# Self-attention units over four row groups, grouped first maxima, and stores by two engines in one fused decoder kernel

## The chip, the cores and the metric

The kernel runs on one core of a Trainium2 chip. The metric is the device time of one execution in microseconds. A lower time is better.

## The reference

The reference is a chain of two layers on x of shape (2, 512, 128), each a gated cross-attention block and a gated mixture of experts, with a layer norm ahead of each of the four. The part that the change touches is the self-attention of the third block:

```python
x = x * 0.1
nx = _ln(x, g_ln1, b_ln1)
q = _heads(nx @ W_sq + b_sq, B)      # NH = 16 heads of HD = 8
k = _heads(nx @ W_sk + b_sk, B)
v = _heads(nx @ W_sv + b_sv, B)
s = jnp.einsum('bhqd,bhkd->bhqk', q, k) * SCALE
p = jax.nn.softmax(s, axis=-1)
so = _merge(jnp.einsum('bhqk,bhkd->bhqd', p, v), B) @ W_so + b_so
x = x + so
```

There are 2 batches of 512 tokens, so 32 score matrices of 512 x 512. Ahead of it stand the first block and an 8-expert layer, behind it a cross-attention to 77 context rows, a feed-forward layer and a 24-expert layer.

## The kernel before, in words

All engines are programmed by hand, each with its own instruction list, and joined by semaphores. Each engine takes its list in order; so do SyncE's (SP's) transfers.

The self-attention has 8 **units** (UNITS): unit u is batch u // 4 and a group of 4 heads. A unit has 4 **steps** (`st`, 32 in all), one for each tile of 128 keys. The scores are computed twice. First, for the maxima, a **row tile** is 128 queries of one head against all 512 keys: TensorE multiplies it into one bank of PSUM (`score_row_tile`, line 1704) and VectorE takes the row maximum (`row_max`, line 1298). A unit has 16 row tiles (MU). Then the scores are computed transposed, keys by queries, two heads at a time (`score_pair`, line 1729), with the row maximum taken off inside the product, ScalarE takes the exponential of 1024 columns at once (line 808), and `values` (line 1743) multiplies it with the values of four heads on four column groups.

For products in bfloat16 with enough precision, keys and queries are split into three bfloat16 parts (`split` on GpSimd, lines 587 to 589). Parts of all head dimensions must come to lie on 72 partitions, so each part goes through DRAM: SP stores them to k_d and q_d (`store_keys`, line 425, `store_queries`, line 431, three copies of each query part) and loads them back as K9 and Q9 (`load_packed`, lines 444 and 446). The maxima, transposed by TensorE (`max_transpose`, line 1493), negated by ScalarE (`negate_max`, line 766) and split by GpSimd into three parts (lines 598 to 601), go by three transfers into rows 72 to 74 of Q9 (`load_max`, line 456), where the score product takes them off.

Before the first step there is a **lead-in**: layer norm, projections (`project_heads`, line 1679, `project_values`, line 1670), evacuation by ScalarE (lines 772 and 773), splitting, stores and loads. While the parts travel, TensorE computes the 16 row tiles of unit 0 from the float32 keys `kf` and queries that are masked to one head (`first_row_tile`, line 1712), and 12 more from the loaded parts; `LEAD = 28` row tiles are done before step 0. In every step that follows four more row tiles stand, as long as there are any, so that the maxima of a unit are there one unit ahead. Row tiles, transposed maxima and transposed outputs share a ring of three PSUM banks (`RING`, `ring_order`, `ring_free`); a bank is written again only after its reader is done.

The order around the steps, on TensorE:

```python
score_pair(2 * st)
row_tiles(n + 0, 2)
score_pair(2 * st + 1)
row_tiles(n + 2, 1)
if st % TB == 1 and st // TB + 1 < UNITS:
    max_transpose(st // TB + 1)
values(st - 1)
row_tiles(n + 3, 1)
```

Fillers (`spin`, line 1497) are products whose result nobody reads.

Of the kernel before, what the change touches and what calls it, by code (L numbers as in the profile page):

```python
# [44 lines left out]
LEAD = 28  # L45
# [7 lines left out]
ATTN0_STEP = 27  # L53
BIAS_BANK = (5, 4, 6, 7, 5, 4, 6, 7)
# [22 lines left out]
def flamingo_kernel(nc, a, out):  # L77
    ctx = ExitStack()
    with ctx:
# [25 lines left out]
        def r1(start, n, parts=P):  # L105
# [28 lines left out]
        qmask = [r1(at, 512) for at in (16384, 16896, 23552, 24064)]  # L134
        krest = r1(19456, 512)
# [80 lines left out]
        mneg = sb("mneg", [MU, P])  # L216
        mparts = R0[0:MU, 4096:4096 + UNITS * 3 * P // 2].bitcast(BF16).rearrange("p (u i c) -> p u i c", u=UNITS, i=3)
# [28 lines left out]
        q_d = nc.dram_tensor("q_d", (B, HG, 3, 3, 32, SEQ), BF16).ap()  # L246
        k_d = nc.dram_tensor("k_d", (B, HG, 3, 32, SEQ), BF16).ap()
# [9 lines left out]
        zeroed, y0_zeroed, sent_ready = sem("zeroed"), sem("y0_zeroed"), sem("sent_ready")  # L257
        ln_stats, ln_std, ln_out, ln_tp, xT_ready = (
# [21 lines left out]
        qk_mm, v_mm, qk_ready, q_parts, k_parts, v_ready = (  # L280
            sem("qk_mm"), sem("v_mm"), sem("qk_ready"), sem("q_parts"), sem("k_parts"), sem("v_ready"))
        part_wr = sems("part_wr", 2)
# [3 lines left out]
            sem("s1_mm"), sem("s1_max"), sem("max_tp"), sem("max_neg"), sem("max_parts"))  # L286
        s2_mm, s2_exp, pv_mm, oT_ready, o_tp, o_norm = (
# [57 lines left out]
        K_0, Q_0, K_1, Q_1, V_1 = 1, 3, 7, 8, 9  # L345
        masked = (2, 4, 5, 6)

        ring_order = [("row", n) for n in range(MU + 2)] + [("max", 0)] + [("row", n) for n in range(MU + 2, LEAD)]  # L350
        for st in range(TB * UNITS + 1):
            ring_order += [("row", n) for n in range(LEAD + 4 * st, LEAD + 4 * st + 3) if n < MU * UNITS]
            if st % TB == 1 and st // TB + 1 < UNITS:
                ring_order.append(("max", st // TB + 1))
# [6 lines left out]
            ring_order += [("row", n) for n in range(LEAD + 4 * st + 3, LEAD + 4 * st + 4) if n < MU * UNITS]  # L361
        ring_use = {use: i for i, use in enumerate(ring_order)}
        ring_bank = lambda kind, k: RING[ring_use[kind, k] % 3]
        row = lambda v: v.rearrange("(a d) -> a d", a=1)
# [4 lines left out]
        def _(sp):  # L369
# [52 lines left out]
            def store_keys(b, hg):  # L422
# [11 lines left out]
            def load_packed(b, hg):  # L434
# [4 lines left out]
                elif hg == 0:  # L439
                    sp.wait_ge(part_wr[1], 64 * (HG - 1) * (b + 1))  # L440
# [19 lines left out]
            for hg in (1, 0, 2, 3):  # L460
                store_keys(0, hg)
# [1687 lines left out]
```

## Time and profile before

| what | us |
|---|---|
| three timed runs | 425.45, 428.9, 434.55; median 428.9 |
| span of the profiled execution, first to last instruction | 422.2 |
| PE busy in the span | 374.8 (89%) |
| DVE (VectorE) busy | 265.5 (63%) |
| ACT (ScalarE) busy | 204.3 (48%) |
| POOL (GpSimd) busy | 119.6 (28%) |

The profile is of one execution. Its own device time is not among the timed runs; its span leaves out what lies ahead of the first and behind the last instruction. Times inside it are microseconds from the span's start. PE is TensorE's matmul stream, PEld its weight loads; a matmul in float32 stands in the trace as two rows; SPq is SyncE issuing transfers. Busy shares are means over the whole span and say little of one stage.

### The profile page before, as it was taken

The numbers are of one execution on the slowest core, as the hardware profiler recorded it, in microseconds if no ns is written. First come the engines' busy times: TensorE is split into PE (matmuls) and PEld (weight loads), VectorE is DVE, ScalarE is ACT, GpSimd is POOL, SyncE is SP. The second block draws the span as 40 slices with busy tenths as digits, with TensorE's granted clock in tenths as the row PEclk, the third lists the DMA queues.
The fourth block names the chain that finished last, engine by engine and source line by source line (L and its number), as shares of the span: only waits on it lengthen the run. The fifth ranks groups of instructions, "written<-read, shape, count | busy, mean of one in ns | idle before, by whom it ended". The sixth has DMA issues, their size and how long they took to land.

```text
span 422.2 us, 7074 instructions
## 1 busy us (share of the span) xinstructions
PE 374.8 (89%) x2658; PEld 214.9 (51%) x2658; DVE 265.5 (63%) x682; ACT 204.3 (48%) x326; POOL 119.6 (28%) x160
## 2 busy tenths in 40 slices
PE   7799899899898899999998899986997899889960
PEld 2577548794344223232322576553575424577960
DVE  5536772232889888988833787536369666874427
ACT  4231512320324676776688497663825444655300
POOL 4210178753233537001110000020000056562351
PEclk9999599999999999999999999999999999899995
DMA  5499711414066564000000000002999877331242
GB/s 117 117 112 290 256 50 43 133 43 124 10 142 190 138 170 113 2 3 1 4 1 2 0 2 0 2 0 88 383 326 292 264 237 235 123 106 39 54 98 53
DMA packets 35877, 46.03 MB, mean 109 GB/s; under 512 B 4778, under 2 KB 21682, under 8 KB 35844
## 3 DMA queue, kind: packets, MB, share of 16 engines
q1 hardware_dynamic: 33156, 38.57, 32.7%
q0 software_dynamic: 2688, 7.02, 5.9%
q8 instruction: 21, 0.34, 0.4%
q14 instruction: 12, 0.10, 0.1%
HBM read 31.67 MB, written 13.78 MB: 108 GB/s over the span
## 4 chain that ended last, share of the span: by engine, by line
PE 44%; DVE 14%; DMA 9%; ACT 6%; issue 5%; POOL 3%; SPq 2%; DVEq 0%; POOLq 0%; ACTq 0%
PE ps L1743 7%; PE ps L1493 6%; PE ps L1729 6%; PE ps L1704 5%; PE ps L2042 4%; PE ps L2071 3%; PE ps L1848 2%; DMA R<-h_d,srow 2%; PE ps L1662 2%; PE ps L1857 2%; PE ps L1648 2%; DVE st L1027 1%; ACT R L843 1%; PE ps L1992 1%; DMA y_d<-R 1%
## 5 line engine op out<-in xcount | busy, mean ns | idle before, releaser
L1298 DVE TENSOR_REDUCE early<-ps 128x1 f32<-128x512 f32 x128 | 81.4, 685 | 9.9 <-PE ps L1704 6.6
L808 ACT ACTIVATE R<-ps 128x1024 f32<-128x1024 f32 x64 | 62.5, 1019 | 20.9 <-PE ps L1729 20.0
L1493 PE MATMUL ps<-ident,R 128*77 128x128 f32 (+1 forms) x216 | 33.0, 287 | 7.6 <-DVE R L1083 1.8
L1704 PE MATMUL ps<-R 72*128 72x512 bf16 x112 | 38.1, 381 | 0.9 <-DVE early L1298 0.8
L1493 PEld LDWEIGHTS ps<-ident,R 128*77 128x77 f32 (+1 forms) x216 | 24.8, 148 | 26.9 <-issue 9.9
L1729 PE MATMUL ps<-R 75*128 75x512 bf16 x128 | 37.4, 379 | 1.1 <-DMA R<-R 1.0
L652 POOL DMA_INDIRECT R<-h_d,srow x16 | 16.8, 1048 | 70.8 <-DMA h_d<-ff 63.9
L1743 PE MATMUL ps<-R,vaug 128*9 128x512 f32 x256 | 33.5, 595 | 0.6 <-ACT R L808 0.6
L1497 PE MATMUL ps<-early,ones_b 128*128 128x512 bf16 (+1 forms) x102 | 27.6, 418 | 1.6 <-POOL ident L524 1.6
L1704 PEld LDWEIGHTS ps<-R 72*128 72x128 bf16 x112 | 10.8, 96 | 31.5 <-DVE early L1298 20.9
L569 POOL DMA_INDIRECT disp_d<-R,srow x16 | 16.3, 1018 | 30.8 <-DVE srow L1203 26.2
L1848 PE MATMUL ps<-R 128*128 128x308 f32 x64 | 19.3, 427 | 1.8 <-DVE R L1361 1.8
L598 POOL CAST R<-mneg 16x128 bf16<-16x128 f32 x8 | 2.2, 279 | 65.3 <-ACT mneg L766 65.3
L2042 PE MATMUL ps<-R 128*128 128x264 bf16 x144 | 18.8, 292 | 2.0 <-ACT R L929 1.7
L843 ACT COPY R<-ps 77x512 f32<-77x512 f32 x32 | 16.9, 579 | 7.2 <-PE ps L1493 7.2
L1729 PEld LDWEIGHTS ps<-R 75*128 75x128 bf16 x128 | 12.1, 98 | 13.7 <-ACT R L808 2.8
L1358 DVE TENSOR_REDUCE small<-ps 128x8 f32<-128x616 f32 x16 | 12.8, 799 | 8.5 <-PE ps L1848 8.4
L687 ACT ACTIVATE std<-var_eps 128x4 f32<-128x4 f32 (+1 forms) x12 | 2.5, 205 | 32.1 <-DVE var_eps L1036 32.1
L2042 PEld LDWEIGHTS ps<-R 128*128 128x128 bf16 x144 | 14.4, 103 | 6.8 <-ACT R L929 2.2
L1264 DVE TENSOR_SCALAR R<-ps,vcol 128x256 f32<-128x256 f32 x16 | 7.0, 479 | 17.2 <-PE ps L1648 17.2
L582 POOL DMA_INDIRECT y_d<-R x16 | 15.6, 972 | 7.6 <-DVE R L1269 3.9
L1992 PE MATMUL ps<-R 128*32 128x512 f32 x144 | 16.5, 595 | 1.3 <-ACT R L900 0.8
(341 smaller groups left out, 729.9 us busy)
## 6 DMA issues: line engine op xcount, KB each, us to landing
R<-in_L_ffn_W_dram SPq DMA_DIRECT2D x1, 6144.0 KB, 19.6
h_d<-R SPq DMA_DIRECT2D x12, 256.0 KB, 3.4
q_d<-R SPq DMA_DIRECT2D x24, 96.0 KB, 1.9
R<-k_d SPq DMA_DIRECT2D x24, 96.0 KB
R<-q_d SPq DMA_DIRECT2D x8, 288.0 KB
R<-in_L_ffn_w_dram SPq DMA_DIRECT2D x1, 2048.0 KB, 18.1
h_d<-ff SPq DMA_DIRECT2D x6, 256.0 KB, 2.8
disp_d<-R SPq DMA_DIRECT2D x1, 1032.0 KB, 13.4
```

The costliest lines, as they stand in the source:

```text
L652: g.indirect_dma_start(got1[q % 4][:, k, :], None, h1_d[0:(blk + 1) * QUADS * P, :], bass.IndirectOffsetOnAxis(ap=growh[:, k, t:t + 1], ax ...
L808: s.activation(probs[idx % 4], ps[:, 2 * (idx % 2):2 * (idx % 2) + 2, :].rearrange("p b t -> p (b t)"), ACT.Exp, scale=QK_SCALE).then_inc( ...
L843: s.copy(PT[t // TB][:, h:h + 4, (t % TB) * P:(t % TB + 1) * P], ps[0:J, 4 + j, :].rearrange("p (h q) -> p h q", h=4)).then_inc(c_PT, 1)
L1298: v.tensor_reduce(mcol[:, u, col:col + 1], bank(ring_bank("row", n)), AX.X, ALU.max).then_inc(s1_max, 1)
L1493: return m.transpose(dst, src, ident[0:k, 0:k])
L1497: m.matmul(ps[:, at, 0:columns], ones_b[:, :], zeros[:, 0:columns // 2].bitcast(BF16), start=True, stop=True)
L1704: m.matmul(bank(ring_bank("row", n)), Q9[0:KQ, b, h, t * P:(t + 1) * P], K9[0:KQ, b, h, :], start=True, stop=True).then_inc(s1_mm, 1)
L1729: ins = m.matmul(bank(2 * (idx % 2) + j), K9[0:KM, b, h, kt * P:(kt + 1) * P], Q9[0:KM, b, h, :], start=True, stop=True)
L1743: ins = m.matmul(ps[32 * hh:32 * hh + HD + 1, 6, :], vaug[:, b * TB + kt, 4 * hg + hh, :], probs[(2 * st + hh // 2) % 4][:, (hh % 2) * SEQ ...
L1848: ins = m.matmul(ps[:, 2 * (un % 2) + j, 0:4 * J], qcT[:, t * P:(t + 1) * P], kbd[:, t // TB, h:h + 4, :].rearrange("p h j -> p (h j)"), s ...
L1992: ins = m.matmul(ps[32 * j:32 * j + 32, W1_BANKS[i % 3], :], slots1T[:, M1 * e + 32 * blk:M1 * e + 32 * blk + 32], W1[:, e, :], start=True ...
L2042: ins = m.matmul(ps[:, chunk_bank(4 * gr + f) + half, 0:CG // 2], hparts[(2 * gr + b) % 6][:, part, f * P:(f + 1) * P], slot1h[gr + TB * b ...
```

## The change

The four parts of it:

- **Units over four row groups.** A unit's four heads are now one of each group of 32 partitions (heads j, 4 + j, 8 + j, 12 + j). A mask now keeps every fourth partition of all 128, so that a row tile of one head is a product over 32 rows, and three or four such products of different heads use different row groups of the array.
- **First maxima in groups.** The 16 row tiles of unit 0 and three of unit 1 are made in six groups (`GROUPS`, `row_group`), each into three or four banks, with one reduction per group (`group_maxima`). `LEAD` is 19 now; steps 0 to 4 have five row tiles, later ones four. The query and the value projection of batch 1 move into steps 1 and 3 (`QUERY_STEP`, `VALUE_STEP`).
- **Stores of 32 partitions by two engines.** Query parts are stored once and copied by the load's source; ScalarE issues the stores of two of the four groups of batch 0 and the load of unit 0's queries. ScalarE makes the second parts by a cast, GpSimd the subtractions; GpSimd also scales the layer norm of batch 1 and adds the value bias.
- **First step's maxima by products.** The maxima are split into parts before they are transposed (by VectorE for unit 0, by GpSimd for the others), in bfloat16, into one 48 x 128 tile. Step 0 takes them off by 16 small products; later units load them with one transfer instead of three. `max_transpose` moves from the second step of a unit to the third, behind the values.

The diff, cut to its core:

```diff
-LEAD = 28
+GROUPS = ((0, 4, 0), (4, 3, 5), (7, 3, 0), (10, 3, 5), (13, 3, 0), (16, 3, 5))
+LEAD = 19
+QUERY_STEP, VALUE_STEP = 1, 3
...
-        q_d = nc.dram_tensor("q_d", (B, HG, 3, 3, 32, SEQ), BF16).ap()
-        k_d = nc.dram_tensor("k_d", (B, HG, 3, 32, SEQ), BF16).ap()
+        q_d = nc.dram_tensor("q_d", (B, 3, 32, HG, SEQ), BF16).ap()
+        k_d = nc.dram_tensor("k_d", (B, 3, 32, HG, SEQ), BF16).ap()
...
+        def store_part(eng, b, hg, d, parts, done):
+            rows, cols = slice(32 * hg, 32 * hg + 32), slice(b * SEQ, (b + 1) * SEQ)
+            eng.dma_start(d[b, :, :, hg, :].rearrange("i k t -> k i t"), parts[rows, :, cols]).then_inc(done, 16)
+        def load_queries(eng, b, hg):
+            eng.wait_ge(q_wr, 16 * HG * (b + 1))
+            src = q_d[b].rearrange("i (d j) g t -> j (i d) (g t)", j=4)[hg]
+            eng.dma_start(Q9[0:KQ, b, 4 * hg:4 * hg + 4, :].rearrange("r h t -> r (h t)"),
+                          src.unsqueeze(1).to_broadcast([3 * HD, 3, HG * SEQ])).then_inc(ld_qk[hg], 16)
...
+            def load_keys(b, hg):
+                sp.wait_ge(k_wr, 16 * HG * (b + 1))
...
+                src = k_d[b].rearrange("i (d j) g t -> j d i (g t)", j=4)[hg]
+                for i in range(3):
+                    sp.dma_start(K9[24 * i:24 * i + 24, b, 4 * hg:4 * hg + 4, :].rearrange("r h t -> r (h t)"),
+                                 src).then_inc(ld_qk[hg], 16)
...
-                for i in range(3):
-                    sp.dma_start(Q9[KQ + i:KQ + 1 + i, b, 4 * hg:4 * hg + 4, :].rearrange("p h (t q) -> p (h t) q", q=P),
-                                 mparts[:, u, i, :]).then_inc(ld_max[u % 2], 16)
+                sp.dma_start(Q9[KQ:KM, b, 4 * hg:4 * hg + 4, :].rearrange("p h (t q) -> p (h t) q", q=P),
+                             mneg[:, u, :]).then_inc(ld_max[u % 2], 16)
...
+            sp.wait_ge(x2_ready, T)
+            wait_split(sp, "k2", 0)
+            for hg in (0, 1):
+                store_part(sp, 0, hg, k_d, kparts, k_wr)
+            wait_split(sp, "q2", 0)
+            for hg in (0, 1):
+                store_part(sp, 0, hg, q_d, qparts, q_wr)
+            load_keys(0, 0)
+            load_packed(0, 1)
+            load_max(0)
+            load_packed(0, 2)
+            load_packed(0, 3)
...
+            s.copy(kparts[:, 1, 0:SEQ], krest).then_inc(qk_ready, 1)
+            wait_copied(act, "qf", 0)
+            s.activation(qmask[1], qf[:, 0:SEQ], ACT.Copy, scale=hmask[:, 0, 1:2]).then_inc(qk_ready, 1)
+            wait_split(act, "qrest", 0)
+            s.copy(qparts[:, 1, 0:SEQ], qrest).then_inc(qk_ready, 1)
...
+            for hg in (2, 3):
+                store_part(act, 0, hg, k_d, kparts, k_wr)
+            copy_values(0)
...
+            for hg in (2, 3):
+                store_part(act, 0, hg, q_d, qparts, q_wr)
+            s.activation(tmp8[0:1, 0:1], ident[0:1, 0:1], ACT.Exp)
+            load_queries(act, 0, 0)
+            evac_xT(2, V_LN1, [1], 4)
             negate_max(0)
...
+            group_maxima(0)
+            scale_factors(2, 1, again=True, ready=scales_ready)
+            for i in range(1, NGR - 1):
+                group_maxima(i)
...
+            def row_group(i):
+                first, count, at = GROUPS[i]
...
+                elif i >= 2:
+                    pe.wait_ge(s1_max, i - 1)
+                for k in range(count):
+                    u, r = (first + k) // MU, (first + k) % MU
+                    t, rows = r // 4, slice(32 * (r % 4), 32 * (r % 4) + 32)
+                    ins = m.matmul(bank(at + k), qmask[u][rows, t * P:(t + 1) * P], kf[rows, 0:SEQ],
+                                   start=True, stop=True)
...
+                if st == 0:
+                    for j in range(2):
+                        h = 2 * pair + j
+                        m.matmul(bank(2 * pair + j), K9[0:KQ, b, h, 0:P], Q9[0:KQ, b, h, :], start=True, stop=False)
+                    for j in range(2):
+                        h = 2 * pair + j
+                        for t in range(TB):
+                            at = TB * h + t
+                            ins = m.matmul(ps[:, 2 * pair + j, t * P:(t + 1) * P], tile_row_b[:, at:at + 1].to_broadcast([3 * MU, P]),
+                                           mneg[:, 0, :], start=False, stop=(t == TB - 1))
```

The next rows are the order of TensorE's list in the lead-in, before: L1679 projects keys and queries, L1670 values, L1712 is a first row tile, L1704 a row tile from loaded parts, L1493 a transpose (early holds the maxima, xn the normed tokens), L1497 a filler.

```order
L1679 MATMUL ps<-xT,wx_qk 128x512 x2
L1670 MATMUL ps<-wx,xT 128x128 x4
L1712 MATMUL ps<-attnT,R 128x512 x16
L1704 MATMUL ps<-R 128x512 x2
L1493 MATMUL ps<-ident,early 16x128
L1493 MATMUL ps<-ident,xn 128x128 x4
L1704 MATMUL ps<-R 128x512 x2
L1679 MATMUL ps<-xT,wx_qk 128x512
```

And now, on the same engine and place (L1767 projects keys and queries, L1758 values, L1815 is a product of a group, L1577 a transpose, L1825 the max product, L1581 a filler):

```order
L1815 MATMUL ps<-attnT,R 128x512 x7
L1581 MATMUL ps<-early,ones_b 128x512
L1815 MATMUL ps<-attnT,R 128x512 x3
L1758 MATMUL ps<-wx,xT 128x128 x4
L1581 MATMUL ps<-early,ones_b 128x512
L1815 MATMUL ps<-attnT,R 128x512 x3
L1577 MATMUL ps<-ident,xn 128x128 x4
L1815 MATMUL ps<-attnT,R 128x512 x3
L1767 MATMUL ps<-xT,wx_qk 128x512
L1825 MATMUL ps<-ident_b,mparts 48x128
```

The row tiles from loaded parts are gone from the lead-in, the value projection stands between groups, and of batch 1 only the keys are projected ahead of the max product.

In GpSimd's list, before, the parts of unit 0's maxima (L598 to L601) stand ahead of the splits of batch 1's keys and queries (L587 to L589, attnT and attn hold them), and L609, the value bias, behind:

```order
L598 CAST R<-mneg 16x128
L599 TENSOR_TENSOR mneg<-mneg,R 16x128
L600 CAST R<-mneg 16x128
L601 TENSOR_TENSOR R<-mneg,R 16x128
L587 TENSOR_TENSOR attnT<-attnT,R 128x512
L588 CAST R<-attnT 128x512
L589 TENSOR_TENSOR R<-attnT,R 128x512
L587 TENSOR_TENSOR attn<-attn,R 128x512
L588 CAST R<-attn 128x512
L589 TENSOR_TENSOR R<-attn,R 128x512
L609 TENSOR_TENSOR vaug<-vaug,bias 128x64x8
```

Now, on the same engine (L631 is the value bias, L639 to L642 the splits of batch 1, L650 to L653 the parts of unit 1's maxima):

```order
L631 TENSOR_TENSOR vaug<-vaug,bias 128x64x8
L639 TENSOR_TENSOR attnT<-attnT,R 128x512
L640 CAST R<-attnT 128x512
L642 TENSOR_TENSOR R<-attnT,R 128x512
L639 TENSOR_TENSOR attn<-attn,R 128x512
L640 CAST R<-attn 128x512
L642 TENSOR_TENSOR R<-attn,R 128x512
L650 CAST mparts<-early 128x16
L651 TENSOR_TENSOR mrest<-early,mparts 128x16
L652 CAST mparts<-mrest 128x16
L653 TENSOR_TENSOR mparts<-mrest,mparts 128x16
```

Unit 1's parts stand behind the split of the queries of batch 1, which are now projected in step 1; unit 0's parts are no longer on this engine.

## Rows read from the trace of the kernel before

**Rows 1.** Chain of waits that ended last, from 126 us: start us, us, what.
```profile
126.94 2.77 DMA q_d<-R
...
134.24 4.28 DMA R<-R
...
138.65 0.59 PE ps L1729 x2
...
151.44 0.98 PE ps L1743 x8
...
163.47 0.98 PE ps L1743 x8
...
211.57 0.98 PE ps L1743 x8
...
213.94 0.97 PE ps L1743 x8
```

**Rows 2.** Timeline of 104 to 151 us: start us, us, engine, line, operation, out<-in, count.
```profile
110.97 1.98 PE L1679 MATMUL ps<-xT,wx_qk 128*128 128x512 f32 x4
...
115.69 14.00 PE L1712 MATMUL ps<-attnT,R 128*128 128x512 f32 x32 [1.84 <-ACT R L778]
...
133.56 0.69 ACT L772 ACTIVATE attnT<-ps,vcol 128x512 f32<-128x512 f32 x1 [1.47 <-PE ps L1679]
...
134.90 1.16 POOL L587 TENSOR_TENSOR attnT<-attnT,R 128x512 f32<-128x512 f32 x1 [2.08 <-ACT R L773]
...
140.95 1.19 POOL L609 TENSOR_TENSOR vaug<-vaug,bias 128x512 f32<-128x512 f32 x1
...
143.36 0.28 POOL L598 CAST R<-mneg 16x128 bf16<-16x128 f32 x1 [1.22 <-ACT mneg L766]
...
147.15 2.54 DVE L1298 TENSOR_REDUCE early<-ps 128x1 f32<-128x512 f32 x4 [0.28 <-PE ps L1704]
...
148.25 0.38 PE L1704 MATMUL ps<-R 72*128 72x512 bf16 x1
...
149.76 0.60 PE L1729 MATMUL ps<-R 75*128 75x512 bf16 x2
```

**Rows 3.** The page's costliest groups: busy us, mean ns of one, idle before, releaser.
```profile
L1298 DVE TENSOR_REDUCE early<-ps 128x1 f32<-128x512 f32 x128 | 81.4, 685 | 9.9 <-PE ps L1704 6.6
...
L1358 DVE TENSOR_REDUCE small<-ps 128x8 f32<-128x616 f32 x16 | 12.8, 799 | 8.5 <-PE ps L1848 8.4
...
L1264 DVE TENSOR_SCALAR R<-ps,vcol 128x256 f32<-128x256 f32 x16 | 7.0, 479 | 17.2 <-PE ps L1648 17.2
```

**Rows 4.** The page's head and its clock line, 40 slices of 10.6 us.
```profile
span 422.2 us, 7074 instructions
...
PEclk9999599999999999999999999999999999899995
```

**Rows 5.** What writes or reads q_d: time from issue to landing.
```profile
DMA to landing us min/median/max: 1.7/1.9/3.5
```

**Rows 6.** Windows: from:to, length, busy of engines, clock, DMA share, GB/s.
```profile
106.50:107.00 0.50, 0.50 (x4) 0.25 (x3) 0.50 (x4) 0.00 (x0) 0.00 (x0) 1.00 0.15 38
...
155.00:156.00 1.00, 1.00 (x11) 0.31 (x4) 0.44 (x2) 0.74 (x1) 0.85 (x3) 1.00 0.82 205
156.00:157.00 1.00, 1.00 (x7) 0.39 (x4) 1.00 (x2) 0.69 (x1) 0.92 (x3) 1.00 0.85 180
```

**Rows 7.** Timeline of 178 to 187 us.
```profile
178.32 0.27 PE L1493 MATMUL ps<-ident,early 128*16 128x128 f32 x1
...
179.93 2.54 DVE L1298 TENSOR_REDUCE early<-ps 128x1 f32<-128x512 f32 x4 [0.56 <-PE ps L1704]
...
182.32 0.66 PE L1493 MATMUL ps<-ident,R 128*128 128x128 f32 x4
```

**Rows 8.** DMA issues of 179 to 187 us: count, KB each, median us to landing.
```profile
R<-R SPq DMA_DIRECT2D x3, 4.0 KB, 1.7
```

**Rows 9.** Timeline of TensorE, 32 to 56 us.
```profile
42.12 1.96 PE L1580 MATMUL ps<-wg,xT 128*128 128x8 f32 x16
```

More of the change, by code:

```diff
@@ L341, in flamingo_kernel, with rows_of @@
         chunk_bank = lambda c: 2 * (c % 2) if c < 4 * (NG - 1) else 2 * (c % 4 % 3)
-        K_0, Q_0, K_1, Q_1, V_1 = 1, 3, 7, 8, 9
-        masked = (2, 4, 5, 6)
-        ring_order = [("row", n) for n in range(MU + 2)] + [("max", 0)] + [("row", n) for n in range(MU + 2, LEAD)]
+        def rows_of(st):
+            count = 5 if st < 5 else 4
+            first = LEAD + 4 * st + min(st, 5)
+            return [n for n in range(first, first + count) if n < MU * UNITS]
+        ring_order = []
         for st in range(TB * UNITS + 1):
-            ring_order += [("row", n) for n in range(LEAD + 4 * st, LEAD + 4 * st + 3) if n < MU * UNITS]
-            if st % TB == 1 and st // TB + 1 < UNITS:
+            rows = rows_of(st)
+            ring_order += [("row", n) for n in rows[:-1]]
+            if st % TB == 2 and st // TB + 1 < UNITS:
                 ring_order.append(("max", st // TB + 1))
@@ L360, in flamingo_kernel @@
                 ring_order.append(("sum", 0))
-            ring_order += [("row", n) for n in range(LEAD + 4 * st + 3, LEAD + 4 * st + 4) if n < MU * UNITS]
+            if st == QUERY_STEP:
+                ring_order.append(("q", 1))
+            if st == VALUE_STEP:
+                ring_order.append(("v", 1))
+            ring_order += [("row", n) for n in rows[-1:]]
         ring_use = {use: i for i, use in enumerate(ring_order)}
         ring_bank = lambda kind, k: RING[ring_use[kind, k] % 3]
+        NGR = len(GROUPS)
+        max_bank = lambda u: ring_bank("max", u) if u else 3
+        value_bank = lambda b: ring_bank("v", 1) if b else 3
+        project_bank = lambda b, n: (6, 7, 4, ring_bank("q", 1))[2 * b + n]
+        by_heads = lambda v: v.rearrange("p (h t) -> p h t", t=TB)
+        maxima = lambda u: mcol[:, u, :].rearrange("p (t h) -> p h t", t=TB)
         row = lambda v: v.rearrange("(a d) -> a d", a=1)
@@ new lines, in _ @@
+            value_bias(0)
+            split(kf, kparts, "k", 1)
+            split(qf, qparts, "q", 1)
+            for u in range(1, UNITS):
+                pool.wait_ge(s1_max, NGR + MU * (u + 1) - LEAD)
+                pool.wait_ge(max_tp, u)
+                me.link(g.tensor_copy(by_heads(mparts[:, 0, :]), maxima(u)))
+                me.link(g.tensor_tensor(by_heads(mrest[:, :]), maxima(u), by_heads(mparts[:, 0, :]), ALU.subtract))
+                me.link(g.tensor_copy(mparts[:, 1, :], mrest[:, :]))
+                g.tensor_tensor(mparts[:, 2, :], mrest[:, :], mparts[:, 1, :], ALU.subtract).then_inc(max_parts, 1)
+                if u == 1:
+                    value_bias(1)
```

373 lines of the change are left out of this document (201 added, 172 removed).

## Prediction

> **What bounds the kernel now.** I read four views in this order. The chain that ended last comes first [rows 1]. In the lead-in of the first self-attention stage it runs through transfers: a store of queries to q_d at 126.94 that took 2.77 us, then R<-R at 134.24 (the maxima, line 456), 4.28 us, and only then the first score pair (line 1729) at 138.65. From there on it is TensorE alone, one group of value products (line 1743) after the other. So this part has two pieces: a lead-in from the projections at 110.97 [rows 2] to 138.65, 27.7 us, ended by transfers; and 32 steps. Four of them take 163.47 - 151.44 = 12.03 us; one to which nothing is added takes 2.82 (VectorE's 2.54 us for four maxima and 0.28 of waiting for TensorE [rows 2]). From step 25 on there are no row tiles left, and a step takes 213.94 - 211.57 = 2.37 us or less.
>
> The timeline [rows 2] shows what the engines do. In the lead-in TensorE computes 16 row tiles in float32 over 128 rows, 14.00 us or 0.86 us each; VectorE takes the maximum of each, 0.685 us by itself [rows 3], 0.635 in a series. GpSimd splits a batch of keys or queries in 3.0 us (two splits from 134.90 to 140.95). The costliest groups [rows 3] and the page's head [rows 4] give the single prices and the clock.
>
> **The change, part by part.** Clock times are this trace's. Its span is 422.2 us [rows 4]; the three timed runs have the median 428.9 (425.45 to 434.55), which I take for the profiled execution's own time as well (6.7 us lie around the span). The sum is subtracted from it.
>
> *Lead-in, computing.* The second projection ends at 112.95 (110.97 + 1.98); the first masked queries need it and an evacuation of 0.7: 113.7. A group of three or four row tiles lies on different 32-row groups of the array. No row shows products over row groups; the nearest are four value products on four column groups, which end in 0.98 us [rows 1], against 0.86 for one tile alone. Bounds: 0.98 and 4 x 0.86 = 3.44. I take 1.0, as width and type are the same. The Trainium skill, TensorEngine Tiling (Array Packing), Key Properties, says that tiles of the array load and multiply independently of each other; by that the group costs the 1.0 of the sum, and no run here shows it for row groups.
>
> Group maxima: 685 ns for 512 elements and 799 for 616 [rows 3] give 1.1 ns an element, so up to 2.4 us for four tiles and 1.8 for three; 0.635 a tile is the other end, 1.9. I take 2.3 and 1.75. VectorE: 113.7 + 1.15 + 2.3 = 117.2; scale factors 0.4, 117.6; groups 1 to 4, 7.0, 124.6; four part operations of 0.2, 125.4; product and negation 0.5. The maxima are there at **126.0**, where now they land at 138.5 (134.24 + 4.28).
>
> *Lead-in, transfers.* GpSimd makes only subtractions (1.16 us) now, two tensors in turn, and ScalarE the casts between: keys are split at about 118.1, queries at 119.2. The key stores go at once. Two of the query stores stand on ScalarE behind the copied values: group 2 waits for the first maxima (117.2), values follow (near 119.3), copy 0.6, so these stores go at 120.0 and 120.5. At the median of 1.9 us or the 2.8 of the chain's store [rows 1, 5] the queries are in DRAM at 122.4 to 123.3, against 129.7 now. The first step needs unit 0, and TensorE right behind the first pair unit 1 (row tile 19): 1152 KB. Loads of this kind ran at 180 to 205 GB/s [rows 6], so at 200 they take 5.8 us from the first byte at 122.6, to 128.4. But the source of a key load now has 8 rows outermost, not 24. Bounds by rows: not slower than now, or in proportion to the transfer into three partitions, which crept at 38 GB/s [rows 6], some 100 for eight. I take 135: 576/135 + 576/200 = 7.1 us, 129.7, landed 130.2, and unit 0 at 128.3. The Trainium skill, DMA: Bandwidth & Descriptors, Why a DMA increments its semaphore by 16 and not by 1, has the rule that speaks against this part: a transfer is spread over the largest number of engines up to 16 that divides the outermost counts of both sides, here 8 instead of 12 for keys and 3 for the maxima; by it keys run at two thirds of their rate, and unit 1 lands 1.4 us later than by the old one. The 15% share of the three-partition transfer, near 3 of 16, agrees [rows 6].
>
> So the first pair moves from 138.65 to **128.3**: 10.3 us.
>
> *Given back in steps 0 to 3.* Only 19 row tiles are done ahead instead of 28, two projections of batch 1 move into the steps, and step 0 adds its maxima by 16 small products. Pair 0: 0.43 + 8 x 0.08 = 1.1 (a product of 128 columns costs between 0.055, a quarter of the 0.22 by which two products of 512, 0.60, exceed one, 0.38 [rows 2], and 0.165, a transpose [rows 7]). Row tile 19 waits for unit 1 until 130.3. Then VectorE paces: its maxima at 0.635 let row tile 27 go at 135.4; values 0.98, 136.4; query projection 0.99, 137.4. ScalarE evacuates it twice, 1.3 us as at 133.56: 138.7. GpSimd splits it, 3.0: 141.8, and only then makes the parts of unit 1's maxima, which stand behind in its queue: four operations, now 0.28 us and more with 128 columns [rows 2]; with 16 columns between 0.8 and 1.6 together, I take 1.1: 142.9. TensorE comes to the max product of step 2 at 140.8 and waits **2.1 us**; behind it stand a row tile and all of step 3, and VectorE and ScalarE wait for those. Step 3: two pairs 0.87, five row tiles 1.1, values 0.98, value projection 0.9, latency: 4.1. Step 4 starts at 147.0, now at 149.76 [rows 2]: **2.8 us** of the 10.3 are left.
>
> *Later.* Step 4 has a fifth row tile, 5 x 0.635 = 3.18 on VectorE against 2.82: +0.4. Step 25 has row tiles where it has none now: +0.5. Six max products in bfloat16 for transposes of 0.27 [rows 7]: -0.15 each, -0.9. In a steady step the unit's last maximum ends at 180.6 (179.93 + 0.69) and the product is due at 182.3 [rows 7]: 1.7 us for parts of 0.8 to 1.6, free, or late by 0.25 a unit with latencies. The maxima land 1.7 us after issue [rows 8], 2.3 after the product, with 3.5 until the next unit's pair: free. The last unit's product comes in a shorter step: +0.3. Sum +0.3. **2.8 - 0.3 = 2.5 us; 428.9 - 2.5 = 426.4.** Some 0.7 us that VectorE does more ahead of the experts' tiles (line 1264) is hidden by its 17.2 us of waiting for TensorE there [rows 3]; without that cover it would cost 0.7.
>
> **The rivals.**
> *A, the likeliest, as summed.* With its bounds (row tile 19 between 128.4 and 132, products -0.4 and +1.3, the parts at 1.6 in every unit +2.0) it lies between 422.5 and 430.5.
> *B, nothing waits.* First pair at 126.0, unit 1 there in time, so VectorE's queue is shorter (together -3.7), and no wait at the max product (-2.1): 420.6. For it: stores shrink from 1536 to 768 KB a batch. Against: the queries' split stands in GpSimd's queue ahead of the parts, and the loads are as many as before.
> *C, the row groups run one after the other.* 16 tiles of 0.86 from 113.7 with values and fillers, 1.6, end at 129.1; transposes, group 5 and the projection, 4.1, then the product: the first pair at 133.7, 5.4 later than in A, less the 0.7 that row tile 19 no longer waits: 431.1, slower than before by 2. It decides from the point where a group costs more than VectorE's 1.75 us. For it: no row shows row groups. Against: the column groups' 0.98.
> *D, the clock falls.* The granted clock was 0.5 of full speed (1.2 GHz, not 2.4) from 42 to 53 us [rows 4], after products of 8 columns at 42.12 [rows 9]; from 53 to 359 it was full. Now TensorE would wait 0.4 to 1 us before each group and 2.3 before pair 0. If the clock falls there for 6 to 20 us of work bound by TensorE, half of that is lost: +3 to +10, middle 433. It decides if the projection near 124 takes 2 us instead of 0.99. Against: the full clock through the waits around 138.
>
> **How the numbers follow.** A 0.58, B 0.18, C 0.12, D 0.12. About 2%, 8.6 us, is what a measurement of this kernel can tell from no change. Faster by more (under 420.3): half of B and A's far tail, 0.13. Slower by more (over 437.5): a third of D and C's tail, 0.05. Within: 0.82. The range takes A and C whole, most of B and the lower half of D: 419.8 to 433.5.
>
> **What would show it.** Right: row groups of about 1 us, group maxima of 1.75, the first pair near 128, TensorE idle some 2 us before step 2's max product with GpSimd as the releaser, step 4 near 147, units of 12 us after it. Wrong: groups of 2.6 us (C), a granted clock under 1.00 between 114 and 140 (D), row tile 19 without a wait (B), or a wait in every unit, at the max product or at the pair for its maxima.

## The result, and the profile after

The changed kernel took 434.6 us (median of 4, 432.1 to 436.7), the kernel before 428.7 in the same comparison (4, 425.5 to 434.6): ratio 1.019, interval 1.011 to 1.027. A second, longer comparison gave 432.6 (12 executions, 428.2 to 442.6) against 431.1 (23, 422.3 to 436.7), ratio 1.0065, interval 1.001 to 1.012. The ratios leave out executions far above the fastest of a kernel, so they are not quotients of the medians. Both intervals lie above 1, so the change costs something, by the two ratios 1.9 and 0.7 per cent; both are under the 2% which the prediction called the least that such a measurement can tell from no change. The forecast was 2.5 us less than the kernel before.

The page's head and clock line after; those of before are in [rows 4].

```profile
span 432.1 us, 7064 instructions
...
PEclk9998699899995879999999999999999999799995
```

There is a dip in the slices from 130 us on (5, 8, 7) that the line of before does not have. The timeline of TensorE after, through the lead-in and the first steps (columns as in [rows 2]; L1815 is a row group, L1825 the max product, L1838 and L1849 score pairs, L1801 row tiles, L1866 values, L1767 and L1758 projections):

```profile
111.59 1.98 PE L1767 MATMUL ps<-xT,wx_qk 128*128 128x512 f32 x4
114.50 1.14 PE L1815 MATMUL ps<-attnT,R 32*128 32x512 f32 x8 [0.93 <-ACT R L833]
116.33 1.13 PE L1815 MATMUL ps<-attnT,R 32*128 32x512 f32 x6 [0.69 <-ACT attn L814]
...
125.34 1.13 PE L1767 MATMUL ps<-xT,wx_qk 128*128 128x512 f32 x2 [0.52 <-ACT xT L725]
126.39 0.24 PE L1825 MATMUL ps<-ident_b,mparts 128*48 128x128 bf16 x1
129.61 1.00 PE L1838 MATMUL ps<-R 72*128 72x512 bf16 x2 [2.97 <-DMA R<-q_d]
130.54 1.03 PE L1843 MATMUL ps<-R,tile_row_b 48*128 48x128 bf16 x8
131.60 1.03 PE L1801 MATMUL ps<-R 72*128 72x512 bf16 x2
...
139.19 1.90 PE L1866 MATMUL ps<-R,vaug 128*9 128x512 f32 x8
141.02 2.08 PE L1767 MATMUL ps<-xT,wx_qk 128*128 128x512 f32 x2
...
143.31 0.60 PE L1849 MATMUL ps<-R 75*128 75x512 bf16 x2
...
148.65 0.24 PE L1825 MATMUL ps<-ident_b,mparts 128*48 128x128 bf16 x1 [1.97 <-POOL mparts L653]
...
153.36 2.08 PE L1758 MATMUL ps<-wx,xT 128*128 128x128 f32 x8
155.23 0.63 PE L1801 MATMUL ps<-R 72*128 72x512 bf16 x1
155.66 1.06 PE L1849 MATMUL ps<-R 75*128 75x512 bf16 x2
```

Read the durations first. The same projection takes 1.13 us at 125.34 and 2.08 at 141.02; two products of 512 columns take 0.60 at 143.31 and 1.06 at 155.66. The windows after say why (the clock is the column after the five engines, as in [rows 6]):

```profile
126.00:129.60 3.60, 0.63 (x3) 0.12 (x2) 1.71 (x2) 1.42 (x3) 1.30 (x2) 1.00 0.60 170
129.60:143.00 13.40, 13.36 (x44) 4.47 (x45) 5.75 (x9) 4.10 (x4) 1.61 (x2) 0.50 0.47 129
143.00:150.00 7.00, 4.71 (x25) 1.45 (x24) 4.03 (x7) 3.79 (x6) 3.69 (x7) 0.98 0.20 46
150.00:157.50 7.50, 7.50 (x28) 3.11 (x27) 3.51 (x6) 3.06 (x4) 1.20 (x1) 0.54 0.45 126
157.50:200.00 42.50, 42.50 (x247) 13.13 (x248) 38.13 (x65) 31.05 (x37) 11.92 (x25) 1.00 0.14 37
```

From 129.6 to 143.0 the granted clock is 0.50 (1.2 GHz), and TensorE is busy for 13.36 of 13.40 us while VectorE, which the forecast had as the pacer here, works for 5.75. From 150 to 157.5 it is low again. The first stretch stands behind the wait of 2.97 us ahead of the first pair, the second behind the wait of 1.97 us ahead of the max product.

VectorE's group maxima and GpSimd's list ahead of that max product, after:

```profile
115.71 2.29 DVE L1367 TENSOR_REDUCE early<-ps 128x4 f32<-128x2048 f32 x1 [1.18 <-PE ps L1815]
...
118.46 6.74 DVE L1367 TENSOR_REDUCE early<-ps 128x3 f32<-128x1536 f32 x4
```

```profile
144.54 1.15 POOL L639 TENSOR_TENSOR attn<-attn,R 128x512 f32<-128x512 f32 x1 [13.24 <-ACT R L820]
...
147.54 0.20 POOL L650 CAST mparts<-early 128x16 bf16<-128x16 f32 x1
...
148.38 0.22 POOL L653 TENSOR_TENSOR mparts<-mrest,mparts 128x16 bf16<-128x16 f32 x1
```

A group of four maxima takes 2.29 us, one of three 6.74 / 4 = 1.69. GpSimd's split of the queries ends where the four parts begin, and the last part releases the product at 148.65, as forecast.

For comparisons I use one length, the **stage**: from the start of the first row group to the first pair of step 4, after 155.66 - 114.50 = 41.2 us. In the kernel before, the same start is 2.91 us behind that of the key projection (114.50 - 111.59), so 110.97 + 2.91 = 113.88, and the stage was 149.76 - 113.88 = 35.9 [rows 2]. By the forecast it would have been 147.0 - 113.88 = 33.1. What lies behind the attention (191 to 199 us in the runs of this study, whatever the kernel) spreads more than the change is worth; the stage does not have that noise in it.

### The profile page after: what moved, and what is told of

Read it like the earlier page. It is cut to its first block, busy times and chain, and to the rows that moved or that the text cites. A ratio compares the mean times of both kernels' runs of the same rounds, so it can differ in the third digit from the quotient of the medians.

```text
span 432.1 us, 7064 instructions
## 1 busy us (share of the span) xinstructions
PE 381.2 (88%) x2676; PEld 215.2 (50%) x2676; DVE 261.1 (60%) x671; ACT 205.8 (48%) x328; POOL 117.4 (27%) x159
## 4 chain that ended last, share of the span: by engine, by line
PE 53%; DVE 10%; DMA 8%; ACT 7%; issue 3%; POOL 3%; SPq 0%; ACTq 0%; DVEq 0%; POOLq 0%
PE ps L1866 6%; PE ps L1801 6%; PE ps L1849 6%; PE ps L1577 6%; PE ps L2163 4%; PE ps L1581 3%; PE ps L2192 3%; PE ps L1969 2%; DMA R<-h_d,srow 2%; PE ps L1746 2%; PE ps L1732 2%; PE ps L2113 2%; PE ps L1978 2%; DMA R<-q_d 2%; ACT R L912 1%
## 5 line engine op out<-in xcount | busy, mean ns | idle before, releaser
L1373 DVE TENSOR_REDUCE early<-ps 128x1 f32<-128x512 f32 x109 | 69.1, 685 | 19.9 <-PE ps L1801 19.5
L1801 PE MATMUL ps<-R 72*128 72x512 bf16 x109 | 39.8, 413 | 0.4 <-ACT R L820 0.3
L1577 PE MATMUL ps<-ident,R 128*77 128x128 f32 (+1 forms) x216 | 33.0, 287 | 7.5 <-DMA R<-disp_d 2.3
L1849 PE MATMUL ps<-R 75*128 75x512 bf16 x124 | 37.8, 393 | 0.1
L697 POOL DMA_INDIRECT R<-h_d,srow x16 | 17.1, 1068 | 73.4 <-DMA h_d<-ff 66.6
L1577 PEld LDWEIGHTS ps<-ident,R 128*77 128x77 f32 (+1 forms) x216 | 24.8, 148 | 22.1 <-issue 9.0
L1866 PE MATMUL ps<-R,vaug 128*9 128x512 f32 x256 | 35.2, 623 | 0.6 <-ACT R L872 0.6
L1581 PE MATMUL ps<-early,ones_b 128*128 128x512 bf16 x101 | 27.7, 423 | 1.6 <-POOL ident L552 1.6
L1801 PEld LDWEIGHTS ps<-R 72*128 72x128 bf16 x109 | 10.9, 102 | 29.1 <-DVE early L1373 17.1
L2163 PE MATMUL ps<-R 128*128 128x264 bf16 x144 | 18.6, 293 | 0.9 <-ACT R L998 0.9
L1849 PEld LDWEIGHTS ps<-R 75*128 75x128 bf16 x124 | 12.4, 101 | 13.1 <-issue 2.6
L1581 PEld LDWEIGHTS ps<-early,ones_b 128*128 128x128 bf16 x101 | 10.3, 105 | 14.7 <-issue 4.3
L1732 PE MATMUL ps<-R 128*128 128x256 f32 x64 | 16.8, 411 | 0.7 <-issue 0.7
```

The source lines that it names most:

```text
L1373: v.tensor_reduce(mcol[:, u, r:r + 1], bank(ring_bank("row", n)), AX.X, ALU.max).then_inc(s1_max, 1)
L1577: return m.transpose(dst, src, ident[0:k, 0:k])
L1581: m.matmul(ps[:, at, 0:columns], ones_b[:, :], zeros[:, 0:columns // 2].bitcast(BF16), start=True, stop=True)
L1732: ins = m.matmul(ps[:, 2 + 2 * (e % 2) + f // 2, (f % 2) * C0:(f % 2 + 1) * C0], w1_0[:, e, f * P:(f + 1) * P], slots0T[:, e * C0:(e + 1) ...
L1801: m.matmul(bank(ring_bank("row", n)), Q9[0:KQ, b, h, t * P:(t + 1) * P], K9[0:KQ, b, h, :], start=True, stop=True).then_inc(s1_mm, 1)
L1849: ins = m.matmul(bank(2 * (idx % 2) + j), K9[0:KM, b, h, kt * P:(kt + 1) * P], Q9[0:KM, b, h, :], start=True, stop=True)
```

## The experiments

Two explanations stood against each other. **Clock:** TensorE's waits, which the change opens, let the clock fall, and the work behind them runs at half rate. **Queue:** transfers and VectorE set the pace there, and a slow TensorE only fills their time. The results, each stage from that run's profile:

| run | stage, us | stretches at 0.5 | median, us (executions) | before in that comparison | ratio to before |
|---|---|---|---|---|---|
| e1_fill_pair | 41.6 | two | 430.8 (4) | 430.8 (13) | 1.012 |
| e2_fill_max | 38.0 | one | 431.4 (4) | 430.8 | 1.018 |
| e3_fill_both | 38.9 | one | 428.2 (10) | 430.8 | 1.008 |
| e4_parts_first | 37.4 | one | 430.1 (4) | 430.8 | 1.014 |
| after_again | 42.2 | two | 432.6 (12) | 431.1 (23) | 1.007 |
| e7_fill_three | 35.0 | none | 423.4 (6) | 431.1 | 0.988 |
| e5_fill_parts | 34.3 | none | 425.6 (6) | 431.1 | - |
| e8_keys12 | 33.4 | none | 427.1 (12) | 431.1 | 1.003 |
| e9_gaps | 41.5 | two | 432.0 (1) | 428.3 (17) | - |
| e11_keys_only | 42.4 | two | 433.0 (10) | 428.3 | 1.015 |
| e10_load_max | 34.5 | one | 426.7 (6) | 428.3 | 0.990 |
| e12_best | 32.4 | none | 425.9 (6) | 428.3 | - |
| before_a, _b, _c | 35.9, 35.3, 39.4 | none, none, one | 426.3, 426.3, 434.3 (1 each) | 430.4 (17) | - |
| e13_parts_max | 36.8 | one | 426.6 (12) | 430.4 | 0.997 |

The ratio is formed as in the first section; a dash means that none was formed. Its interval lies wholly below 1 in e7_fill_three (0.982 to 0.994) and e10_load_max (0.981 to 0.999) only. The argument below rests on the stages.

### The first wait filled: e1_fill_pair

```diff
             project_heads(1, 0)
             max_transpose(0)
+            for i in range(12):
+                spin(512, 2)
```

> 12 fillers of 512 columns (0.215 us each) stand in TensorE's wait of 2.97 us ahead of the first score pair; nothing else changes. Theory clock (the granted clock falls behind this wait, and the 13.4 us at 0.5 that follow cost the time): clock 1.00 from 129.6 on, the max product of step 2 near 144.2 instead of 148.65 (the chain over VectorE's maxima, the query projection, its split and the parts sets it), 4.4 us less than the changed kernel's 434.6: 430. The later wait stays, so the second fall at 150.3 may stay too. Theory queue (transfers and VectorE set the pace of the first steps, TensorE at half clock is only waiting for them): max product still near 148, 434. Theory fillers harm (they sit in the way of the pair): 435 or more.

The pair ran at full rate, and then the wait had moved: row tile 19 (line 1801) waited 1.71 us for unit 1's queries, and the pair behind it took 0.90 instead of 0.59. The timeline of e1_fill_pair:

```profile
130.13 0.59 PE L1838 MATMUL ps<-R 72*128 72x512 bf16 x2
...
132.99 0.60 PE L1801 MATMUL ps<-R 72*128 72x512 bf16 x2 [1.71 <-DMA R<-q_d]
133.43 0.90 PE L1838 MATMUL ps<-R 72*128 72x512 bf16 x2
```

The fall went with the wait, 3.7 us later behind the first row group, and the stage stayed as long (41.6). The expected 4.4 us did not come; the clock explanation had assumed that one filled wait was enough.

### The second wait filled, and both: e2_fill_max, e3_fill_both

```diff
+                if u == 1:
+                    ring_free("max", u)
+                    for i in range(8):
+                        spin(512, max_bank(u))
                 pe.wait_ge(max_parts, u + 1)
```

> 8 fillers of 512 columns stand in TensorE's wait of 1.97 us ahead of the max product of step 2. Theory clock: the first fall stays (0.5 from 129.6 to 143), the second one (0.5 from 150.3 to 157.1) goes, and the work in it takes half the time, about 3 us less: 431.5. Theory queue: the clock there hides waits for VectorE, 434. If the second fall comes from the first stretch of low clock and not from the wait, it stays and the time is 434 too.

> Both sets of fillers. Theory clock: clock 1.00 from 113 to 260, step 4 starts near 150 instead of 155.7 (the forecast's 147.6 on this trace's time, and what its split and VectorE's queue were short), 7 us less than 434.6: 427.5. Theory queue: 433 to 434.

With the second wait filled, the second stretch is gone in both. The windows of e2_fill_max, the first low stretch and the time behind the max product:

```profile
124.80:138.00 13.20, 12.06 (x42) 4.23 (x42) 5.75 (x9) 4.10 (x4) 2.32 (x3) 0.50 0.48 135
...
146.00:153.00 7.00, 7.00 (x43) 2.73 (x42) 6.03 (x10) 4.81 (x7) 1.19 (x1) 1.00 0.46 133
```

The stage is 41.2 - 38.0 = 3.2 us shorter, where 3 were expected. From the max product to step 4 it takes 148.54 - 144.03 = 4.5 us instead of 155.66 - 148.65 = 7.0: 2.5 us are what step 3 at half rate had cost. The other 0.7 lie ahead of row tile 19, whose load came sooner in this run (16.4 us behind the first row group instead of 17.1). In e3_fill_both the first stretch stayed, as in e1, behind row tile 19's wait (2.37 us there), and its stage of 38.9 is 2.3 us shorter, not 5.7. Its median came near the expected 427.5 all the same, which shows how little a median of such spread says by itself.

### The wait taken away by order: e4_parts_first

```diff
-            split(qf, qparts, "q", 1)
             for u in range(1, UNITS):
...
                 if u == 1:
+                    split(qf, qparts, "q", 1)
                     value_bias(1)
```

SP's `load_max(1)` goes ahead of the query stores of batch 1 with it.

> GpSimd makes the parts of unit 1's maxima ahead of the split of batch 1's queries, and SP issues load_max(1) ahead of the query stores. The forecast's account of the wait at the max product of step 2 (2.0 us, the split stands ahead of the parts): the wait goes, the max product comes at 146.7. Theory clock: with the wait goes the second fall, 3 us more, so 5 us less than 434.6: 429.6; the first fall stays. Theory queue: the wait moves to another product behind it (VectorE's maxima), 433 to 434.

The wait shrinks to 0.72 us, the second fall is gone, and the stage is 3.8 us shorter, where 5 were expected; row tile 19 stood at 18.1 instead of 17.1 here, which is 1.0 of what is missing. So the forecast's account of this wait (the split stands ahead of the parts) holds.

### All three waits filled: after_again, e7_fill_three, e5_fill_parts

Row tile 19 gets fillers too, 8 of them:

```diff
+                if n == LEAD:
+                    ring_free("row", n)
+                    for i in range(8):
+                        spin(512, ring_bank("row", n))
```

> The changed kernel as it is, against the kernel before, on the chip of the runs below: the single executions of both spread over some 10 us, so the ratio is wanted from more of them. Theory clock: two stretches at 0.5 again, one behind the wait ahead of the first pair (or ahead of row tile 19), one behind the wait ahead of the max product of step 2; 41.2 us from the first row group to the first pair of step 4; ratio to before 1.01 to 1.02. If the low clock of the first profile was one execution's accident: one stretch or none, under 37 us, ratio under 1.005.

> Fillers in three waits of TensorE: 12 ahead of the first pair, 8 ahead of row tile 19 (the wait to which the first one moved when it was filled alone), 8 ahead of the max product of step 2. The change itself is untouched. Theory clock: the clock stays at 1.00 from 113 to 260, and from the first row group to the first pair of step 4 it takes 34 to 35.5 us (33.1 by the forecast, one more as row tile 19 was 17.7 behind the first row group, not 16.4), against 41.2 in the changed kernel: 6 us less. Theory queue (transfers and VectorE): 38 us or more with a full clock.

> Fillers ahead of the first pair and of row tile 19 (12 and 8), and GpSimd's parts of unit 1 ahead of the split of batch 1's queries, so that the wait at the max product is not filled but gone. Theory clock: clock 1.00 throughout, 32.5 to 34 us from the first row group to step 4, 7 to 8.5 us less than the changed kernel, and below the kernel before (35.9 by the same measure) by 2 to 3: ratio 0.993 to 0.996. Theory queue: as the run with three fills, 38 or more.

Both low stretches of the first profile came again in after_again, 42.2 us. With fillers in all three waits the clock stays up. The first row group, row tile 19 and the first pair of step 4 in the timeline of e7_fill_three, and its windows:

```profile
115.09 1.14 PE L1819 MATMUL ps<-attnT,R 32*128 32x512 f32 x8 [0.93 <-ACT R L833]
...
133.05 0.60 PE L1805 MATMUL ps<-R 72*128 72x512 bf16 x2 [0.38 <-DMA R<-q_d]
...
150.05 0.60 PE L1857 MATMUL ps<-R 75*128 75x512 bf16 x2
```


```profile
127.00:133.00 6.00, 5.61 (x30) 2.43 (x31) 1.31 (x1) 2.44 (x4) 2.92 (x3) 1.00 0.65 169
133.00:143.00 10.00, 9.10 (x50) 2.99 (x50) 8.16 (x13) 6.07 (x7) 1.53 (x2) 1.00 0.43 122
...
150.00:157.50 7.50, 7.50 (x41) 2.24 (x39) 6.97 (x12) 5.92 (x7) 1.62 (x3) 1.00 0.51 137
```

The change itself is untouched in e7, only idle time is filled, and the stage falls from 41.2 to 35.0. That is the price of the clock, 6.2 us, although unit 1's load came 0.9 us later here; from row tile 19 to step 4 alone it is 155.66 - 131.60 = 24.1 against 150.05 - 133.05 = 17.0, 7.1 us. VectorE, busy for 8.16 of 10 us now, shows that it had been waiting for TensorE. The queue explanation (38 or more) is out. e7_fill_three is also faster than both kernels: its ratio to before is 0.988, and its six executions (421.8 to 426.4) lie below all twelve of the changed kernel. With the order of e4 instead of the third fill (e5_fill_parts) the stage is 34.3, a little over the 34 expected; row tile 19 came late there, behind its fillers (18.6 us behind the first row group, for 18.0 in e7_fill_three), and from it to step 4 the order saves 1.3 us over the fill.

### Which waits: e9_gaps

The edit of e1_fill_pair, and:

```diff
             for i in range(NGR):
+                if i < 3:
+                    for k in range(3 - i):
+                        spin(512, 4)
```

> The run with 12 fillers ahead of the first pair, where the clock fell behind the next wait (1.71 us, ahead of row tile 19), with the waits of 0.93, 0.69 and 0.36 us ahead of the first three row groups filled as well (3, 2 and 1 fillers). The kernel before has a wait of 1.84 us ahead of its first row tile and keeps its clock, so one wait of this size need not lower it. If the short waits of the lead-in count together with the one behind them: clock 1.00 up to the wait at the max product. If the last wait alone does it: 0.5 again from about 1 us behind row tile 19, and step 4 starts 41 to 42 us behind the first row group.

It waited 1.57 us ahead of row tile 19 and fell there, although the waits ahead of the row groups were filled (0.28 us was left ahead of the first one, and 0.44 ahead of the projection). So those do not explain the fall; why the wait of 1.84 us in the kernel before leaves its clock alone [rows 2, 4] does not follow from this run.

### The loads: e8_keys12, e11_keys_only, e12_best

```diff
-        k_d = nc.dram_tensor("k_d", (B, 3, 32, HG, SEQ), BF16).ap()
+        k_d = nc.dram_tensor("k_d", (B, 104, HG, SEQ), BF16).ap()
...
-                src = k_d[b].rearrange("i (d j) g t -> j d i (g t)", j=4)[hg]
+                src = k_d[b, 3 * hg:3 * hg + 93:4].rearrange("r g t -> r (g t)")
```

The store writes part i of partition k to row 3k + 4i, so the 24 rows of a key load stand at one distance of 4 rows. e8_keys12 is e5_fill_parts with this, e11_keys_only the changed kernel with this alone, e12_best is e8_keys12 without the fillers ahead of row tile 19 and with 10 ahead of the pair.

> The run before this one, and the key parts lie in k_d so that a key load's source has 24 rows outermost instead of 8 (the part's row 3k + 4i of 104 for partition k and part i). The forecast took 135 GB/s for loads with 8 rows and 200 for those with 24. If the rows set the rate: unit 1's loads land 1.4 us earlier, row tile 19 starts 16.3 us behind the first row group instead of 17.7, and step 4 comes 1 us earlier, if its fillers are not in the way. If the 16 transfer engines are shared out over all that is in flight and the sum is the bound: row tile 19 within 0.4 us of the run before.

> The changed kernel with the new layout of k_d alone (24 rows outermost in a key load), no fillers, GpSimd's order as it was. From the run with this layout: unit 0 landed 14.3 us behind the first row group, unit 1 at 15.1, against 15.1 to 15.7 and 17.9 to 18.3. So the wait ahead of the first pair is 1.8 us instead of 2.97 and none is left ahead of row tile 19. If shorter waits are enough to keep the clock: 1.00 until the max product of step 2, step 4 at 36 to 38 us (the second fall stays), 4 us less than the changed kernel. If a wait of 1.8 us lowers it as well: 0.5 from the first pair on, step 4 at 40 us, 1 us less.

> The new k_d layout, parts ahead of the split, and 10 fillers ahead of the first pair, without those ahead of row tile 19, which were in the way there (unit 1 landed at 15.1, row tile 19 started at 17.7). Theory clock with a full clock: row tile 19 at 15.7 to 16, step 4 31.5 to 32.5 us behind the first row group (33.4 with the fillers in the way, 35.9 before, 41.2 in the changed kernel), time 423 to 425, ratio to before 0.985 to 0.993. If VectorE's maxima and not row tile 19 set the first steps: step 4 at 33 to 33.5 as before.

In e8 the fillers were in the way: the eight ahead of row tile 19 ended where it began, so its place (17.7 us behind the first row group) says nothing of the loads. Without them, in e12_best, it still waited a little for its queries and so does:

```profile
128.95 0.59 PE L1841 MATMUL ps<-R 72*128 72x512 bf16 x2 [1.07 <-issue]
...
130.34 0.60 PE L1804 MATMUL ps<-R 72*128 72x512 bf16 x2 [0.25 <-DMA R<-q_d]
...
141.56 0.24 PE L1828 MATMUL ps<-ident_b,mparts 128*48 128x128 bf16 x1 [0.71 <-POOL mparts L655]
```

Its first row group began at 113.67, so row tile 19 stood at 16.7. In the runs with 8 rows outermost in which it waited for its load it stood at 16.4 (e2), 17.3 (e9), 17.7 (e1), 17.8 (after_again), 18.0 (e7), 18.1 (e4) and 18.2 (e3). So 16.7 lies within what the old layout gives, and the gain of 1.4 to 2 us that was expected is not shown.

The traces also tell when unit 1's loads had landed (the last update of their semaphore, in us behind the first row group): 16.4 to 18.3, 17.6 in the mean, in the nine runs with 8 rows, and 15.1 to 17.6, 16.5 in the mean, in the five with 24. That is 1.1 us earlier, with ranges that overlap. But the last of them was also issued 1.8 us earlier (at 9.3 instead of 11.1), as SyncE was done with the key loads sooner; from that issue to the landing it was 7.2 us in the mean with 24 rows and 6.5 with 8. So the higher rate that the forecast gave to 24 rows does not show. Alone, without fillers (e11_keys_only), the layout did not help: there unit 0's loads came so late that the pair waited 5.40 us, at 17.4 behind the first row group, and the clock fell as before. Transfers vary by 1 to 2 us from run to run, as the ranges above show. The stage of e12_best, 32.4 us, is the shortest of all; its median, 425.9, is not below that of e7_fill_three.

### The maxima of the first step: e10_load_max

```diff
-                    if st == 0:
-                        pe.wait_ge(max_neg, 1)
-                    elif st == 1 or st % TB == 0:
+                    if st % TB == 0:
```

The 16 small products are gone with it; the rest is e12_best with 12 fillers.

> Undoes the part on the first step's maxima: unit 0's maxima come by their transfer into rows 72 to 74 of Q9, as in the kernel before, instead of by 16 small products, on top of the new k_d layout, 12 fillers ahead of the first pair and the parts ahead of the split. The transfer landed 15.0 us behind the first row group in the run with this layout, unit 0's loads at 14.3. So the first pair starts 0.5 us later than with products and each pair is 0.55 us shorter. Theory that the products are worth their place only while the transfer is slow: step 4 within 0.5 us of the next run. Theory that they save the wait for the transfer: 1 us or more later than the next run.

The first pair waited 1.29 us more behind its fillers, at 16.1 (e12_best: 15.3), and some 2.5 us behind that wait the clock fell for 7 us. The stage of 34.5 against 32.4 therefore contains both, the transfer and the clock, and does not price the part alone.

### The kernel before again, and the last of the waits: before_a to before_c, e13_parts_max

e13_parts_max is e12_best with 12 fillers ahead of the pair, and 3 ahead of the max product by the edit of e2_fill_max; before_a to before_c are the kernel before, unchanged.

> The kernel before, profiled again. Theory that its profile was typical for the attention and the spread lies behind it: clock 1.00 from 113 to 260, 35.9 us from the place of the first row group (2.91 behind the first projection's start) to the first pair of step 4, the rest of the span 191 to 197. Theory that it was a lucky one: a stretch at 0.5 in the lead-in or the first steps, and 38 us or more.

> As the run before this one: 35.9 us and a full clock in the attention if the profile shown was typical, 38 us or more with a stretch at 0.5 if it was lucky.

> As the two runs before this one: 35.9 us and a full clock in the attention if the profile shown was typical, 38 us or more with a stretch at 0.5 if it was lucky.

> The best version (new k_d layout, parts ahead of the split) with 12 fillers ahead of the first pair instead of 10 and 3 ahead of the max product of step 2, whose wait was 0.71. If what is left of the waits costs nothing but itself: 32.4 us from the first row group to step 4, as with 10 fillers, and 424 to 426. If the fillers get in the way: up to 0.7 us more. If the waits of 1.07 and 0.7 lower the clock in some executions: a time 1 to 3 us below that run's median of 425.9.

Two of three were like the profile shown. The third lost its clock in the same place, with no change at all, in a run in which the maxima landed 1 us later. Timeline and windows of before_c:

```profile
138.98 0.59 PE L1729 MATMUL ps<-R 75*128 75x512 bf16 x2 [2.06 <-DMA R<-R]
```

```profile
134.00:140.00 6.00, 3.93 (x24) 2.22 (x23) 4.29 (x8) 3.63 (x6) 5.53 (x6) 1.00 0.84 184
140.00:147.00 7.00, 7.00 (x23) 1.77 (x21) 4.47 (x8) 3.74 (x5) 2.80 (x6) 0.53 0.45 118
```

That stage took 39.4 us, some 3.5 more than the profile of before; 1.0 of them is the later landing itself. So the kernel before pays now and then, in one profile of four, part of what the changed one paid in both of its profiles. This may be part of why the second comparison shows a smaller loss (1.5 us between the medians) than the stages do (41.2 - 35.9 = 5.3 us); how often it happens is not known.

The clock of e13_parts_max fell too, behind waits of only 0.47 and 0.66 us with a pair between them, and its 36.8 us are 4.4 more than e12_best's. In e12_best the waits in the same two places were 1.07 and 0.25 us, together longer, and the clock stayed full. So the sum of the last waits does not decide either, and fillers of a fixed number don't guard against the fall.

## Why the prediction was wrong

**What held.** The row groups run side by side: 1.13 us for three tiles as for four, forecast 1.0 (a choice between 0.98 and 3.44 by likeness to the column groups, which came true); rival C is out. Group maxima 2.29 and 1.69, forecast 2.3 and 1.75. The negated maxima were there at 126.94, on the time of the trace of before 126.3 (everything from the first projection on starts 0.62 later here), forecast 126.0. The first pair moved from 138.65 to 129.61 - 0.62 = 129.0, forecast 128.3: 9.7 us of the 10.3. GpSimd's four parts took 148.60 - 147.54 = 1.1, as taken, and TensorE's wait for them was 1.97, forecast 2.1, with the releaser named.

**The step that failed.** "Step 4 starts at 147.0": it started at 155.66 - 0.62 = 155.0, 8.0 us later. The sum of steps 0 to 3 went from 0.43 for a pair and 0.98 for values up to 4.1 for step 3 by durations at the full clock throughout. They ran at half of it for 13.4 and most of 7.5 us. That was rival D, which got a chance of 0.12 and, with a middle of 433, the time nearest to the measured one; the range took in only its lower half. Its ground for so little was "the full clock through the waits around 138". That wait, in the timeline of before, was 1.01 us:

```profile
138.65 0.59 PE L1729 MATMUL ps<-R 75*128 75x512 bf16 x2 [1.01 <-DMA R<-R]
```

The forecast itself put waits of 2.3 and 2.1 into the new kernel. In before_c the same place had to wait 2.06 us, and the clock fell there too. The evidence was taken from a wait less than half as long as those it was to speak for. The wait of 1.84 us at 115.69 [rows 2], which also left the clock full, came nearer to them, and it would have misled as well. D's own test, the projection near 124, was set too early: that one took 1.13, and the fall came behind the next wait.

**A term mis-sized.** With the clock held (e7_fill_three) the stage takes 35.0, not 33.1. Row tile 19 begins 18.0 us behind the first row group there, forecast 130.3 - 113.88 = 16.4: 1.5 of the 1.8. From row tile 19 to step 4 it is 17.0, forecast 16.7. So the steps came out near their sum, and the load of unit 1 was taken too short: the forecast landing of 130.2 is 16.3 us behind the first row group, and in the nine runs of that layout it came at 16.4 to 18.3 (17.1 in the changed kernel's first profile). The forecast gave the key loads 135 GB/s for their 8 outer rows. The Trainium skill's rule on the engines of a transfer (DMA: Bandwidth & Descriptors, Why a DMA increments its semaphore by 16 and not by 1) points the same way. The traces agree with the count of engines in that rule: a unit's four loads update their semaphore 40 times with 8 rows and 52 times with 24, four times more for each of the three key loads, as 8 and 12 engines would. But the loads with 24 rows did not take less time from issue to landing, so the cause of this 1.5 stays open.

**Later steps.** From step 4 to the last value products of unit 7 it is 81.4 us before and 81.9 in the runs with a full clock there: +0.5, forecast +0.3. Its four terms were not measured one by one, so the agreement of the sum may be chance.

**The start of the sum.** The profiled execution after lasted 434.0 us with a span of 432.1, so 1.9 lie around the span, not 6.7. The profile of before was of an execution near 424, faster than the median, and before_c shows one reason for the others. The forecast subtracted from the median, so its difference does not rest on this.

## What to carry to other kernels

Work taken out of TensorE's way is not yet time won: where the engine then waits for a transfer, the granted clock can fall, and the work behind the wait pays for it, here 6.2 us for two waits of together 5 us. Judge such a rival by the longest waits that the new order opens, not by a shorter wait that the old one survived; and as the length of a wait alone did not decide here, fill the waits in an experiment before trusting the sum. Fillers have to follow the wait, which moves to the next instruction that is not ready; taking the wait away by order is better than filling it where that can be done.

## What the runs showed of the hardware

- **Waits of TensorE ahead of which the clock was full and in or behind which it fell to 0.5, in this stage:** 5.40 (e11), 2.97 (the changed kernel), 2.67 (e4), 2.56 (after_again), 2.37 (e3), 2.06 (before_c), 1.97 or 1.98 ahead of the max product (the changed kernel, after_again, e1, e9, e11), 1.71 (e1), 1.65 (e2), 1.57 (e9), 1.29 (e10), and 0.47 and 0.66 close together (e13). It stayed full behind 1.84 or 1.85 in all four profiles of the kernel before, and behind 1.07 (e12), 1.01 (before) and 0.98 (e5). So the length of the last wait alone does not decide. The low stretches lasted 3 to 17 us (both ends in e11). The Trainium skill (TensorE: Matmul & The Clock Gate, HAM oscillation — how this bites in real kernels) describes a kernel whose products start slow again behind every wait for a transfer. The runs here agree with that for the waits of 1.97 us and more, of which those ahead of the max product were for GpSimd; the 1.84 of the kernel before, a wait for ScalarE, did not lower the clock.
- **Issuing key loads:** six of them took SyncE 4.19 us with 8 rows outermost (the changed kernel) and 2.35 with 24 at one distance (e12_best). The rows of the two kernels:

```profile
121.47 4.19 SPq L475 DMA_DIRECT2D R<-k_d  x6
```

```profile
120.59 2.35 SPq L478 DMA_DIRECT2D R<-k_d  x6
```
